# A macaron block (FFN, attention, FFN): the attention steps in another order, the outer normalisation moved to VectorE

### Which function is being tuned?

```python
def attn(x):                        # x: (2, 512, 256)
    h = layernorm(x) * ln_gamma + ln_beta
    fused = einsum('bsd,ed->bse', h, expand)      # query 32, key 32, linear 512, pre_gelu 512
    geglu = linear * gelu(pre_gelu)
    geglu_local, value = geglu[..., :256], geglu[..., 256:]
    scores = einsum('bqd,bkd->bqk', query, key_) * scale + attn_mask      # causal, with a slope
    attn = einsum('bqk,bkd->bqd', softmax(scores), value)
    return x + einsum('bse,de->bsd', concatenate([geglu_local, attn], -1), project)

def ffn(x):
    return einsum('bsh,dh->bsd', fwht(silu(x @ W1.T) * (x @ W3.T)), W2)

x = x + 0.5 * ffn(_layernorm(x))
x = x + attn(_layernorm(x))         # _layernorm(x) is the "outer normalisation"
x = x + 0.5 * ffn(_layernorm(x))
```

### Which lines change?

Batch 0 is now carried through its projection (`open`, `av`, `out`) before batch 1's `qk`, `loc`, `score` and `val`; the step `qk` of batch 1 stands between the second and third `out` of batch 0. VectorE does the outer normalisation in place, as one pass per tile, x * (1 + rstd) + (-mean * rstd), with two small operations per batch for the factors. The places where VectorE does this, and where it normalises batch 0 for the second FFN, are given by steps.

```diff
         return ([("qk", 0, 0, 0)] + down[:3] + score[0] + down[3:]
-                + loc[0] + t + val[0][:3] + [("qk", 0, 1, 0)] + val[0][3:] + pt[0]
-                + loc[1][:1] + av[0][:1] + score[1] + av[0][1:] + loc[1][1:] + pt[1] + val[1])
-
-    def outputs():
-
-        head, tail, t = tiles("open", 0, 1), tiles("out", 0, 1), tiles("t", 2, 0)
-        return (alternate(tiles("open", 0, 0), tiles("out", 0, 0)) + tiles("av", 0, 1, KD)
-                + head[:2] + t[:1] + tail[:1] + t[1:2] + tail[1:2] + head[2:3] + t[2:3] + tail[2:3] + t[3:]
-                + head[3:] + tail[3:])
+                + loc[0] + val[0][:1] + t + val[0][1:] + pt[0] + head[0] + av[0]
+                + tail[0][:2] + [("qk", 0, 1, 0)] + tail[0][2:] + loc[1] + score[1] + val[1]
+                + pt[1] + tiles("t", 2, 0) + head[1] + av[1] + tail[1])
...
-QK_ROWS_AFTER = {("down", 0, 1, 0): 0, ("pt", 0, 0, NT - 1): 1}
+QK_ROWS_AFTER = {("down", 0, 1, 0): 0, ("loc", 0, 1, KD - 1): 1}
+OUTER_AFTER = {("loc", 0, 0, 0): 0, ("val", 0, 0, NT - 1): 1}
...
-            def add_outer(b):
-
-                pool.wait_ge(rstd_ready, roots_made("attention", b))
-                for t in range(NT):
...
-                    nc.gpsimd.tensor_scalar(outer[:, t % 2], X[:, b, t], mv[:, c, 0:1], rstd[:, c:c + 1],
-                                            ALU.subtract, ALU.mult).then_inc(outer_ready, 1)
-                    pool.wait_ge(outer_ready, n + 1)
-                    pool.wait_ge(normed_ready, NORMED[("t", 1, b, t)] + 1)
-                    nc.gpsimd.tensor_tensor(X[:, b, t], X[:, b, t], outer[:, t % 2], ALU.add).then_inc(outer_added, 1)
...
                     dve.wait_ge(*filled(before))
+                if s[:3] == ("t", 2, 0):
+                    dve.wait_ge(qk_rows, 2 * B)
...
+            def add_outer_norm(b):
+
+                c = slice(stat("attention", b) * NT, (stat("attention", b) + 1) * NT)
+                dve.wait_ge(rstd_ready, roots_made("attention", b))
+                nc.vector.tensor_scalar(outer[:, b, 0], rstd[:, c], 1.0, None, ALU.add).then_inc(outer_scale, 1)
+                nc.vector.scalar_tensor_tensor(outer[:, b, 1], mv[:, c, 0], -1.0, rstd[:, c], ALU.mult, ALU.mult)\
+                    .then_inc(outer_shift, 1)
+                dve.wait_ge(outer_scale, b + 1)
+                dve.wait_ge(outer_shift, b + 1)
+                for t in range(NT):
+                    nc.vector.tensor_scalar(X[:, b, t], X[:, b, t], outer[:, b, 0, t:t + 1], outer[:, b, 1, t:t + 1],
+                                            ALU.mult, ALU.add).then_inc(outer_added, 1)
...
-                if s == ("av", 0, 1, 0):
+                if s == ("loc", 0, 1, KD - 1):
                     ffn_normalize(1, 0)
+                if s in OUTER_AFTER:
+                    add_outer_norm(OUTER_AFTER[s])
```

More of the change, by code:

```diff
@@ L90, in attention @@
         down, t = tiles("down", 0, 1), tiles("t", 1, 1)
-        loc, val, score, pt, av = ([tiles(kind, 0, b, n) for b in range(B)] for kind, n in
-                                   (("loc", KD), ("val", NT), ("score", NT), ("pt", NT), ("av", KD)))
+        loc, val, score, pt, av, head, tail = (
+            [tiles(kind, 0, b, n) for b in range(B)] for kind, n in
+            (("loc", KD), ("val", NT), ("score", NT), ("pt", NT), ("av", KD), ("open", NT), ("out", NT)))
         return ([("qk", 0, 0, 0)] + down[:3] + score[0] + down[3:]
-                + loc[0] + t + val[0][:3] + [("qk", 0, 1, 0)] + val[0][3:] + pt[0]
-                + loc[1][:1] + av[0][:1] + score[1] + av[0][1:] + loc[1][1:] + pt[1] + val[1])
-    def outputs():
-        head, tail, t = tiles("open", 0, 1), tiles("out", 0, 1), tiles("t", 2, 0)
-        return (alternate(tiles("open", 0, 0), tiles("out", 0, 0)) + tiles("av", 0, 1, KD)
-                + head[:2] + t[:1] + tail[:1] + t[1:2] + tail[1:2] + head[2:3] + t[2:3] + tail[2:3] + t[3:]
-                + head[3:] + tail[3:])
+                + loc[0] + val[0][:1] + t + val[0][1:] + pt[0] + head[0] + av[0]
+                + tail[0][:2] + [("qk", 0, 1, 0)] + tail[0][2:] + loc[1] + score[1] + val[1]
+                + pt[1] + tiles("t", 2, 0) + head[1] + av[1] + tail[1])
     def second_ffn():
@@ L107, in second_ffn @@
                 + up[1][1:] + tiles("down", 1, 1))
-    return first_ffn() + attention() + outputs() + second_ffn()
+    return first_ffn() + attention() + second_ffn()
 STEPS = steps()
@@ L235, in build_macaron @@
         gated = sb("gated", [P, GATE_BUFS, S])
-        outer = sb("outer_norm", [P, 2, D])
+        outer = sb("outer_affine", [P, B, 2, NT])
         normed = sb("normed", [P, NT, D])
@@ L271, in build_macaron @@
         bn_done, mv_done, var_ready, rstd_ready = sem("bn_done"), sem("mv_done"), sem("var_ready"), sem("rstd_ready")
-        outer_ready, outer_added, normed_ready = sem("outer_ready"), sem("outer_added"), sem("normed_ready")
+        outer_scale, outer_shift = sem("outer_scale"), sem("outer_shift")
+        outer_added, normed_ready = sem("outer_added"), sem("normed_ready")
         both_var_ready, both_ready = sem("both_var_ready"), sem("both_ready")
@@ L426, in both_norms_scale @@
                 nc.gpsimd.tensor_tensor(both[:, b, 1], both[:, b, 0], minus_half[:], ALU.pow).then_inc(both_ready, 1)
-            def add_outer(b):
-                pool.wait_ge(rstd_ready, roots_made("attention", b))
-                for t in range(NT):
-                    n, c = NT * b + t, stat("attention", b) * NT + t
-                    if n >= 2:
-                        pool.wait_ge(outer_added, n - 1)
-                    nc.gpsimd.tensor_scalar(outer[:, t % 2], X[:, b, t], mv[:, c, 0:1], rstd[:, c:c + 1],
-                                            ALU.subtract, ALU.mult).then_inc(outer_ready, 1)
-                    pool.wait_ge(outer_ready, n + 1)
-                    pool.wait_ge(normed_ready, NORMED[("t", 1, b, t)] + 1)
-                    nc.gpsimd.tensor_tensor(X[:, b, t], X[:, b, t], outer[:, t % 2], ALU.add).then_inc(outer_added, 1)
             for pair in range(NT // 2):
@@ L475, in _ @@
                 reciprocal_roots("attention", b)
-                add_outer(b)
             reciprocal_roots("ffn1", 0)
```

### Where does the old version spend its time?

One profiled execution on the slowest core, in us unless ns is written; L12 is line 12 of the kernel. 1 busy time (PEld: TensorE's weight loads), 2 busy tenths in 40 slices (PEclk: granted clock), 3 DMA queues, 4 the chain that ended last, 5 costly groups with the idle time before them and its releaser, 6 DMA issues.

```text
span 209.4 us, 3127 instructions
## 1 busy us (share of the span) xinstructions
PE 197.2 (94%) x1128; PEld 170.0 (81%) x1128; DVE 133.9 (64%) x295; ACT 96.7 (46%) x192; POOL 56.2 (27%) x46
## 2 busy tenths in 40 slices
PE   7699279999999999999899999999999999999995
PEld 2486258789988879988689899998888999888994
DVE  3679999984559874388978685764765411344511
ACT  2464227669347456266788850353555300244300
POOL 3699572800566900009910000101000000000000
PEclk9999679999999999999999999999999999999999
DMA  6972000080000002000020000000000011000011
GB/s 163 363 250 52 0 3 0 2 327 3 0 0 0 3 0 50 0 3 0 2 50 0 5 0 0 0 3 0 0 5 0 0 50 52 1 0 0 3 50 50
DMA packets 4654, 7.80 MB, mean 37 GB/s; under 512 B 800, under 2 KB 2976, under 8 KB 4384
## 3 DMA queue, kind: packets, MB, share of 16 engines
q1 hardware_dynamic: 4208, 7.21, 10.6%
q10 hardware_dynamic: 432, 0.39, 0.6%
HBM read 6.03 MB, written 1.05 MB: 34 GB/s over the span
## 4 chain that ended last, share of the span: by engine, by line
PE 80%; DVE 12%; DMA 3%; issue 2%; ACT 1%; POOL 1%; SPq 0%; DVEq 0%; ACTq 0%
PE ring L880 48%; PE acc L880 30%; DVE hidden_T L729 4%; DMA w_raw<-w_in 3%; DVE w_split L634 2%; DVE gated L723 2%; PE acc L911 1%; PE acc L979 1%; DVE normed_T L756 1%; DVE affine_T L742 1%; DVE bn L655 1%; DVE normed L673 1%; POOL w_split L447 1%; DVE residual L794 0%; SPq L367 0%
## 5 line engine op out<-in xcount | busy, mean ns | idle before, releaser
L880 PE MATMUL ring<-normed_T,w_split 128*128 128x512 f32 (+1 forms) x396 | 93.6, 393 | 5.6 <-DVE gated L723 5.2
L880 PEld LDWEIGHTS ring<-normed_T,w_split 128*128 128x128 f32 x396 | 73.1, 192 | 21.2 <-DVE gated L723 6.1
L880 PEld LDWEIGHTS acc<-w_split,hidden_T 128*128 128x128 f32 x384 | 46.7, 192 | 0.3
L880 PE MATMUL acc<-w_split,hidden_T 128*128 128x256 f32 x384 | 46.8, 283 | 0.0
L514 ACT ACTIVATE gated<-ring 128x512 f32<-128x512 f32 (+1 forms) x44 | 24.3, 558 | 46.7 <-PE ring L880 45.5
L723 DVE TENSOR_TENSOR gated<-gated,ring 128x512 f32<-128x512 f32 (+1 forms) x44 | 27.8, 635 | 26.2 <-PE ring L880 24.0
L729 DVE TENSOR_TENSOR hidden_T<-gated,hidden_T 128x512 fp32r<-128x512 f32 x36 | 28.7, 798 | 5.2 <-ACT hidden_T L521 4.9
L521 ACT ACTIVATE hidden_T<-gated 128x512 fp32r<-128x512 f32 x36 | 22.6, 627 | 17.8 <-DVE gated L723 17.1
L794 DVE TENSOR_TENSOR residual<-residual,acc 128x256 f32<-128x256 f32 x24 | 10.1, 419 | 26.9 <-PE acc L880 26.8
L419 POOL TENSOR_TENSOR rstd<-var_eps,minus_half 128x4 f32<-128x4 f32 x5 | 5.5, 1097 | 37.8 <-DVE var_eps L664 37.8
L634 DVE TENSOR_TENSOR w_split<-w_raw,w_split 128x512 fp32r<-128x512 f32 x6 | 11.6, 1931 | 2.0 <-ACT w_split L489 2.0
(11 more groups left out here) (76 smaller groups left out, 186.2 us busy)
## 6 DMA issues: line engine op xcount, KB each, us to landing
w_raw<-w_in SPq DMA_DIRECT2D x8, 256.0 KB, 5.1
w_raw<-expand_in SPq DMA_DIRECT2D x1, 1152.0 KB, 5.1
w_raw<-w_in SPq DMA_DIRECT2D x1, 1024.0 KB, 7.6
out<-residual SPq DMA_DIRECT2D x8, 128.0 KB, 1.7
residual<-x_in SPq DMA_DIRECT2D x6, 128.0 KB, 6.4
w_raw<-proj_in SPq DMA_DIRECT2D x1, 512.0 KB, 6.7
normed<-normed SPq DMA_DIRECT2D x4, 128.0 KB, 2.2
residual<-x_in ACTq DMA_DIRECT2D x2, 128.0 KB, 3.0
```

The costliest lines, as they stand in the source:

```text
L880: return nc.tensor.matmul(out, stationary, moving, start=start, stop=stop)
```

### What were the times without the change?

| | |
|---|---|
| time, median of 2 runs | 212.56 us (211.07 to 214.04) |
| the profiled execution | 211.57 us, of it a span of 209.4 us |
| TensorE (PE) busy | 197.2 us (94%) |
| VectorE (DVE) busy | 133.9 us (64%) |
| ScalarE (ACT) busy | 96.7 us (46%) |
| GpSimd (POOL) busy | 56.2 us (27%) |
| share of the chain that ended last | PE 80%, DVE 12%, DMA 3% |
| outer normalisation, first pass (POOL L435) | 8 x 1499 ns |
| gate of 512 columns on DVE (L723) | 635 ns mean |
| low part of 512 columns on DVE (L729) | 798 ns mean |
| high part of 512 columns on ACT (L521) | 627 ns mean |
| 24 ring matmuls of 512 columns in a row (L880) | 5.46 us, so 0.23 us each |

### What was predicted before the run?

TensorE was taken to bound the attention stage. Four waits summed to 10.3 us, less 0.7, about 10, added to 212.6 for 222.6 us; 0.4 us for the clock made 223.0 us, range 218.5 to 227.5.

### Faster or slower?

New time over old: 1.0481, so slower.

The changed kernel takes 223.61 us (median of 11 runs, 222.70 to 227.66), the kernel before, run beside it, 213.78 us (10 runs, 211.07 to 215.59). The ratio is 1.0481, with a 95% interval of 1.0437 to 1.0525: the change makes the kernel 4.8% slower. The profiled execution of the kernel before (211.57 us) was a quick one of its kind, that of the changed kernel (224.39 us) an ordinary one, so the two traces lie further apart (13.2 us of span) than the medians (9.8 us). The span runs from the first to the last instruction; the time holds another 2.2 us outside it in the kernel before (211.57 against 209.4 us) and 1.8 us in the changed one.

The account below looks back on a forecast made before the run.

Parts of the forecast that it names:

- behind the attention products, both batches: Output tails right behind the attention products: copy and split less three matmuls, about 1.0 us per batch, 2.0 us.
- the old wait at qk: TensorE's existing wait in the attention stage, 0.7 us, the most that reordering could gain; subtracted from the sum.
- The clock term: Half clock after a long idle time, as in the first FFN: up to 2.4 us, 0.4 us added for the chance.
- the first wait: After batch 0's probability transposes: both batches' VectorE passes stand ahead of the probability splits, TensorE idle 3.5 us.
- the third and fourth waits: Score 1 directly after loc 1, 2.6 us; batch 1's probability splits behind four value gates at the second FFN's transposes, 2.2 us.
- The other side: VectorE runs ahead in the new order, waits under 3 us together, about 214.5 us; chance of within 2% 0.07.

Follow-up runs that it names:

- qk early: Batch 1's qk put ahead of batch 0's last val step, its rows split behind batch 0's probability splits, against the changed kernel: 224.71 us, ratio 1.0635.

### Why was the prediction right, and where its steps missed?

The forecast was 223.0 us, in 218.5 to 227.5, and slower by over 2%; the time is 223.61 us against 213.78 us.

**The main cause** is the order of steps, not VectorE's new passes. With the order alone, and the outer normalisation left on GpSimd, the kernel took 223.63 us, 5.2% more than before; with the passes alone on VectorE, in the old order, 212.57 us, a ratio of 0.9959. Batch 0's projection right behind its probabilities, and batch 1's scores right behind its loc, leave TensorE nothing to do while VectorE and ScalarE finish what it needs. Its waits in the attention stage (first loc matmul to first matmul of the second FFN) rise from 0.7 to 10.7 us. The runs separate the shares of the moved steps only in part.

The forecast named four groups of waits, each from VectorE's durations; the trace has them all:

| wait of TensorE | forecast, us | measured, us |
|---|---|---|
| ahead of batch 0's projection, for the probability splits | 3.5 | 3.42 |
| behind the attention products, both batches | 2.0 | 2.01 |
| ahead of batch 1's scores, for the q and k rows | 2.6 | 2.87 |
| at the second FFN's transposes, for bank release | 2.2 | 2.44 |
| less the old wait at qk, now gone | 0.7 | 0.68 |
| sum | 9.6, used as 10 | 10.1 |

The sum was put down as "about 10" and went into the time as 10.0, 0.4 us more than its terms give.

**The clock term was mis-sized.** The forecast took 0.4 us, for the chance that TensorE would fall to half clock as it had after an idle 4.2 us in the first FFN. Measured: 24 projection matmuls took 4.63 us behind the first wait and 3.13 us at full clock, 1.5 us in all. When one loc step of batch 1 filled that wait down to 0.66 us, the clock stayed at full behind it.

**The sum was too small for the traces, and the base hid it.** The forecast added 10.0 us and the clock's 0.4 to 212.6 us. In the traces the stage grew by 13.3 us (48.0 to 61.4): 10.1 us of waits (10.74 less 0.68), 1.5 us of clock, and 0.8 us because the eight transposes go in small pieces as VectorE frees their banks (1.73 us from 139.51 to 141.24, of it 0.16 us counted among the waits, where eight took 0.79 us from 97.63 to 98.42). The last 1.0 us stands mostly where a group of matmuls now ends ahead of a wait and runs out: the two groups of ten probability transposes took 1.37 and 1.26 us, where in the kernel before the next group had begun 1.01 us behind the start of such a group. The forecast had no term for either. The medians lie only 9.8 us apart, since the profiled execution of the kernel before was 2.2 us quicker than its median, that of the changed kernel was 0.8 us slower than its own, and 0.4 us lies outside the span. The base was 212.6 us from two runs, where the median of ten came to 213.78 us. That the point is within 0.3% of the time owes something to luck: a difference taken 0.6 us too large (10.4 against 9.8) met a base 1.2 us too low.

**The reading of the third and fourth waits as separate costs was too simple.** Both arise in one stretch, from the end of batch 1's loc to the first half of its projection, and hang on one chain: VectorE to 131.97 us, ScalarE's exponentials, table load of 1.28 us and first value gate to 136.02 us, then both in turn. VectorE was busy for 14.0 us of 15.3 us there (127.01 to 142.29), but not all of it stands in the chain. The forecast left out two parts of it: the table load, and VectorE's normalisation of batch 0 for the second FFN (1.4 us, of it 1.05 us in the chain), which the change put there and which no run moved alone. In turn it counted ScalarE's two copies of the q and k rows into the third wait; they ended at 127.74 us, before VectorE was ready for them, so they cost nothing. With two val steps put ahead of the scores that wait fell from 2.9 to 0.2 us and the kernel took 226.69 us, 3 us more. With the q and k rows made ready earlier it vanished too, and the stretch shortened by 1.55 us, about the 1.4 us of VectorE work that left it; waits at qk and a half clock came in elsewhere, and the whole took 224.71 us.

**The first wait has two parts.** With both outer passes put into VectorE's 5.8 us gap behind the splits, it was 1.91 us instead of 3.42; with a loc step of batch 1 in it, 0.66 us, and the kernel took 219.54 us. So 1.5 us came from where the new passes stood, and the rest from the missing filler. This is the mechanism that the forecast had wrong. It named both batches' passes, 3.4 us together, for a wait of 3.5 us, and of these 1.5 us came through. With the passes left on GpSimd the wait was still 2.06 us, as VectorE still works off val gates and transposed parts there. That the size came out at 3.42 us is in part luck.

**The other side did not come.** The rival, that VectorE would run ahead so that the waits stay under 3 us, needed VectorE free in just the two stretches where TensorE now waits for it.

### What carries over to other kernels?

Before steps are reordered, ask of each wait not how long it is but what independent matmuls the old order put into it; the old order interleaved the batches, and that was what hid VectorE's latency. Where a stretch hangs on one chain through the auxiliary engines, only work taken out of the chain shortens it: a wait filled in one place comes back in the next, and a high busy share does not tell whether one engine or the chain is the limit. Where the engine has a gap behind the wait, filler does not come back: one loc step moved won 4.1 us of the stage in the trace, and 2.3 to 4.1 us in the timed runs.

### What did the runs show of the hardware?

- The half clock does not go by the length of the one idle time before it. It followed waits of 3.42 us, of 2.06 us with the order alone, of 3.37 us with qk early, and in part one of 2.27 us at the transposes with the loc step moved (24 matmuls in 3.84 us, clock 0.78). It did not follow those of 2.87 and 2.44 us of the changed kernel, nor the 1.91 us with the passes in the gap. The Trainium skill, "TensorE: Matmul & The Clock Gate", section "What's actually happening", says that the array's clock is gated between two levels by how busy it has recently been, and that the throttled one is the default. By that rule too the clock falls after idling; the traces agree with the two levels (0.50 behind the idle 4.2 us in the first FFN, 1.00 in most other stretches).
- A two-input subtraction on VectorE and a pass on GpSimd can hold each other up. In the kernel with the order alone one low part took 1.27 us beside GpSimd's two-input add, and the next, with the same shape, 0.69 us beside its one-input pass:

```profile
96.80 1.27 DVE L728 TENSOR_TENSOR hidden_T<-gated,hidden_T 128x512 fp32r<-128x512 f32 x1
...
98.42 0.69 DVE L728 TENSOR_TENSOR hidden_T<-gated,hidden_T 128x512 fp32r<-128x512 f32 x1
...
96.78 0.74 POOL L436 TENSOR_TENSOR residual<-residual,outer_norm 128x256 f32<-128x256 f32 x1
97.50 1.66 POOL L432 TENSOR_SCALAR outer_norm<-residual,mean_var,rstd 128x256 f32<-128x256 f32 x1
```

  The Trainium skill, "SBUF — State Buffer", section "Who interferes with whom", says that a VectorE instruction with two SBUF inputs contends with a GpSimd instruction that reads SBUF. The row of 1.27 us agrees with it; the one of 0.69 us shows that the VectorE instruction is not always the one that takes longer. In the kernel before, the add and the low part both began at 97.40 us, and there the low part took 0.69 us and the add 1.29 us. This may be part of why the passes did not cost on VectorE what they would cost by themselves, which no run here separates.
